# The first expert block's token rows are gathered from expert 0's ranks, ahead of the block table

## The diff under test

Expert 0 always owns the first block, so a token's place in that block is its rank in expert 0 (tokens of other experts are moved out of reach by `far`). VectorE forms a one-hot matrix from these ranks at once, TensorE multiplies it with the token numbers (`ids0`, one column), and VectorE writes `ids_first`, behind the counting of the blocks of each expert. GpSimd gathers the first rows by it without the copy of the column that it made before. On TensorE the turning of these rows now stands ahead of the product `ids` of all blocks and of the wait for the block table. ScalarE scales the turned rows and makes their high half, also ahead of its wait for the table; VectorE is left with the low half of the first block. Later blocks are handled as before.

```diff
-    plan += [(("rank",), "D"), (("ids",), "D")]
+    plan += [(("rank",), "D"), (("ids0",), "D"), (("ids",), "D")]
...
+            link(pool.tensor_copy(id16, token_id))
...
             pool.wait_ge(n2_out, ROWS_OUT)
+            pool.wait_ge(ids0_ok, 1)
+            pool.indirect_dma_start(xt, None, n2_dram, bass.IndirectOffsetOnAxis(ap=ids_first, axis=0),
+                                    bounds_check=N - 1, oob_is_err=False).then_inc(xt_in, 16)
             pool.wait_ge(ids_ok, 1)
-            fetch_tokens(ids_all[:, 1:2], 1)
             pool.wait_ge(routed, 1)
             blocks = pool.value_load(nblocks[0:1, 0:1], min_val=1, max_val=NB)
             pool.wait_ge(total_out, ROWS_OUT)
             pool.wait_ge(ht_ok, 1)
-            fetch_tokens(ids_all[:, 2:3], 2)
+            fetch_tokens(ids_all[:, 2:3], 1)
...
             for u in range(2, EARLY):
                 early_high(u)
+            act.wait_ge(xt_used, 1)
+            for k in range(KD):
+                ins = act.activation(turned[:, k, :], psum[:, 6 * BANK + k * BR:6 * BANK + (k + 1) * BR],
+                                     ACT.Identity, scale=cols[:, 2, k:k + 1], bias=cols[:, 3, k:k + 1])
+            ins.then_inc(turned_ok, 1)
+            act.wait_ge(turned_ok, 1)
+            act.activation(ht[0], turned, ACT.Copy).then_inc(hthi_ok, 1)
             act.wait_ge(routed, 1)
             act.sem_inc(hid_cp, 2)
...
-            expert_blocks(act, high_part, EARLY, tokens_high, block_steps, block_end)
+            expert_blocks(act, high_part, EARLY, None, block_steps, block_end)
...
+            dve.wait_ge(sel_ok, 2)
+            link(dve.tensor_scalar(far, sel[:, :, 0], -2.0 * NOWHERE, 2.0 * NOWHERE, ALU.mult, ALU.add))
             done(dve, ("rank",))
             emptied_by(("rank",), dve.tensor_copy(cum, v3(place(("rank",), (T + 1) * E, P), T + 1)))
             was_emptied(dve, ("rank",))
+            link(dve.tensor_tensor(spot0, cum[:, 0:T, 0], far, ALU.add))
+            for t in range(T):
+                ins = dve.tensor_scalar(row_hot0[:, t, :], iota128, spot0[:, t:t + 1], None, ALU.is_equal)
+            ins.then_inc(spots0_ok, 1)
...
             link(dve.tensor_scalar(base8, start, float(BR), None, ALU.mult))
+            done(dve, ("ids0",))
+            ins = dve.tensor_scalar(ids_first, place(("ids0",), 1), float(NOWHERE), None, ALU.add)
+            emptied_by(("ids0",), ins)
+            was_emptied(dve, ("ids0",))
+            dve.sem_inc(ids0_ok, 1)
             for t in range(T):
                 link(dve.tensor_tensor(cum[:, t, :], cum[:, t, :], base8, ALU.add))
...
-            def first_tokens(b):
-                turn_in(b)
-                tokens_low(b)
...
-            expert_blocks(dve, low_part, 2, first_tokens, block_steps, block_end)
+            expert_blocks(dve, low_part, 2, tokens_low, block_steps, block_end)
...
-            free(pe, ("ids",))
-            pe.wait_ge(spots_ok, 1)
-            for t in range(T):
-                ins = pe.matmul(place(("ids",), NB), row_hot[:, t, :], here16[:, t, :], start=(t == 0), stop=(t == T - 1))
+            free(pe, ("ids0",))
+            pe.wait_ge(spots0_ok, 1)
+            for t in range(T):
+                ins = pe.matmul(place(("ids0",), 1), row_hot0[:, t, :], id16[:, t:t + 1], start=(t == 0), stop=(t == T - 1))
             ins.then_inc(made, 1)
...
             turn_tokens(0)
+            free(pe, ("ids",))
+            pe.wait_ge(spots_ok, 1)
+            for t in range(T):
+                ins = pe.matmul(place(("ids",), NB), row_hot[:, t, :], here16[:, t, :], start=(t == 0), stop=(t == T - 1))
+            ins.then_inc(made, 1)
+
+
+            pe.wait_ge(routed, 1)
+            blocks = pe.value_load(nblocks[0:1, 0:1], min_val=1, max_val=NB)
```

More of the change, by code:

```diff
@@ L298, in gnn_moe_kernel @@
         ids_f = scratch(128, NB)
-        row_hot = v3(A(2, 0, T * 64, P).bitcast(F16), T)
+        id16 = scratch(P, (T + 1) // 2).bitcast(F16)[:, 0:T]
+        far, spot0 = scratch(P, T), scratch(P, T)
+        row_hot, row_hot0 = (v3(A(2, q * T * 64, T * 64, P).bitcast(F16), T) for q in range(2))
         b2_parts = T_[0:112, 3760:3760 + D // 2].bitcast(F16)
         ids_all = T_[:, 3760 + D // 2:3760 + D // 2 + NB + 3].bitcast(U32)
-        ids_now, ids_next = (T_[:, k:k + 1].bitcast(U32) for k in (3760 + D // 2 + NB + 3, 3760 + D // 2 + NB + 4))
-        assert KD * (N + 1) <= 3760 and 3760 + D // 2 + NB + 5 <= 4400
+        ids_now, ids_next, ids_first = (T_[:, 3760 + D // 2 + NB + k:3760 + D // 2 + NB + k + 1].bitcast(U32)
+                                        for k in (3, 4, 5))
+        assert KD * (N + 1) <= 3760 and 3760 + D // 2 + NB + 6 <= 4400
         b1_parts = T_[0:112, 4400:4400 + CW // 2].bitcast(F16)
@@ L348, in gnn_moe_kernel @@
         go = sem("go")
+        spots0_ok, ids0_ok = sem("spots0_ok"), sem("ids0_ok")
         spots_ok, ids_ok, ids_copied = sem("spots_ok"), sem("ids_ok"), sem("ids_copied")
@@ L412, in expert_blocks @@
             blocks = eng.value_load(nblocks[0:1, 0:1], min_val=1, max_val=NB)
-            first_tokens(0)
+            if first_tokens:
+                first_tokens(0)
             for u in range(converted, AHEAD * PER_STEP):
@@ L696, in _ @@
                 pool.sem_inc(go, 1)
-                fetch_rest(ids_all[:, bass.ds(b + 1, 1)], b * 2 + 3)
+                fetch_rest(ids_all[:, bass.ds(b + 1, 1)], b * 2 + 2)
                 pool.wait_ge(ht_ok, b + 2)
                 pool.sem_inc(go, 1)
-                fetch_tokens(ids_all[:, bass.ds(b + 3, 1)], b * 2 + 4)
+                fetch_tokens(ids_all[:, bass.ds(b + 3, 1)], b * 2 + 3)
             blocks = pool.value_load(nblocks[0:1, 0:1], min_val=1, max_val=NB)
@@ L1556, in _, with turn_tokens @@
             ins.then_inc(made, 1)
+            free(pe, ("ids0",))
[3 more added lines that the diff above has]
+            ins.then_inc(made, 1)
+            def turn_tokens(b):
+                pe.wait_ge(xt_in, b * 16 + 16)
+                for k in range(KD):
+                    ins = pe.transpose(psum[:, 6 * BANK + k * BR:6 * BANK + (k + 1) * BR],
+                                       xt[:, k * 128:(k + 1) * 128], ident)
+                ins.then_inc(xt_used, 1)
+            turn_tokens(0)
             free(pe, ("ids",))
@@ L1568, in _ @@
             pe.sem_inc(hid_used, C)
[L1570 to L1577, removed]
             pe.wait_ge(b1_ok, 3)
```

## The program it belongs to

```
h2 = layernorm(x) * ln2_g + ln2_b                # 625 x 768
gate_logits = h2 @ Wg                            # 625 x 8
w, sel = top_k(gate_logits, 1); w = softmax(w)   # one expert, so w = 1
hid = relu(h2 @ W1[e] + b1[e])                   # 768 -> 3072, e = sel of the token
y   = hid @ W2[e] + b2[e]                        # 3072 -> 768
out = x + y
```

## Baseline

| | before |
|---|---|
| median of 3 runs (lowest to highest) | 1158.85 us (1154.31 to 1162.18) |
| time of the profiled execution | 1158.79 us |
| its span in the trace | 1156.7 us |
| mean granted TensorE clock of the span | 0.957 |
| TensorE matmuls busy | 1051.2 us (91%) |
| VectorE busy | 743.6 us (64%) |
| ScalarE busy | 559.0 us (48%) |
| chain that ended last: TensorE, VectorE, DMA, ScalarE | 76%, 12%, 3%, 3% |
| a unit of expert weights, from issue to landing | 768.0 KB, 8.0 us |

### Profiler output for the unedited kernel

One profiled execution on the slowest core, in us unless ns is written; L12 is line 12 of the kernel. 1 busy time (PEld: TensorE's weight loads), 2 busy tenths in 40 slices (PEclk: granted clock), 3 DMA queues, 4 the chain that ended last, 5 costly groups with the idle time before them and its releaser, 6 DMA issues.

```text
span 1156.7 us, 19050 instructions
## 1 busy us (share of the span) xinstructions
PE 1051.2 (91%) x6176; PEld 658.3 (57%) x6177; DVE 743.6 (64%) x1327; ACT 559.0 (48%) x741; POOL 193.5 (17%) x182
## 2 busy tenths in 40 slices
PE   5998768999969699999989669999999999999997
PEld 3555457745746476556677525555555555555554
DVE  6677768793545554528988588971116988989511
ACT  2677556500331124428873446861116877878411
POOL 2000000092005513108000120201001210204000
PEclk9999979999979899997999679999999999999999
DMA  8300010021500830011012659991004999999300
GB/s 300 98 0 1 31 78 1 1 92 53 127 0 2 174 56 1 1 39 68 2 42 96 216 207 375 353 359 33 6 18 157 395 358 390 364 375 375 118 16 3
DMA packets 92144, 155.60 MB, mean 135 GB/s; under 512 B 36388, under 2 KB 36468, under 8 KB 92095
## 3 DMA queue, kind: packets, MB, share of 16 engines
q1 hardware_dynamic: 89694, 149.20, 37.2%
q0 software_dynamic: 2400, 5.77, 1.4%
HBM read 153.21 MB, written 7.77 MB: 139 GB/s over the span
## 4 chain that ended last, share of the span: by engine, by line
PE 76%; DVE 12%; issue 4%; DMA 3%; ACT 3%; DVEq 1%; POOL 1%; SPq 0%; ACTq 0%; POOLq 0%
PE psum L1397 32%; PE psum L1617 17%; PE psum L1592 16%; PE psum L1386 2%; PE psum L1434 2%; PE psum L1601 2%; DMA low<-in_x_dram 1%; DMA low<-in_L_ffn_W_dram 1%; DVE area L1267 1%; PE psum L1513 1%; PE psum L1588 1%; DVE low L1078 1%; DVE low L1079 1%; PE psum L1449 1%; ACT low L866 1%
## 5 line engine op out<-in xcount | busy, mean ns | idle before, releaser
L1267 DVE TENSOR_TENSOR area<-low,area 128x1536 f16<-128x1536 f32 x144 | 245.7, 1753 | 12.4 <-ACT area L911 11.9
L1397 PE MATMUL psum<-area,low 128*125 128x512 f16 (+4 forms) x1116 | 245.6, 381 | 4.6 <-DVE low L1254 2.6
L1592 PE MATMUL psum<-area,low 128*128 128x512 f16 x972 | 220.5, 381 | 0.0
L1617 PE MATMUL psum<-area,low 128*128 128x384 f16 x1296 | 219.2, 327 | 0.0
L911 ACT ACTIVATE area<-low 128x1536 f16<-128x1536 f32 x138 | 200.4, 1484 | 33.6 <-DMA low<-in_L_ffn_W_dram 27.1
L1397 PE MATMUL psum<-area 125*128 125x64 f16 (+10 forms) x1452 | 199.0, 291 | 8.2 <-DVE area L1238 3.7
L1397 PEld LDWEIGHTS psum<-area,low 128*125 128x125 f16 (+2 forms) x1116 | 143.4, 141 | 101.6 <-issue 60.7
L1617 PEld LDWEIGHTS psum<-area,low 128*128 128x128 f16 x1296 | 127.3, 98 | 80.6 <-issue 1.7
L1397 PEld LDWEIGHTS psum<-area 125*128 125x128 f16 (+3 forms) x1452 | 129.0, 124 | 61.8 <-issue 12.7
L1592 PEld LDWEIGHTS psum<-area,low 128*128 128x128 f16 x972 | 95.5, 98 | 113.7 <-issue 2.7
L922 ACT ACTIVATE low<-psum 128x512 f32<-128x512 f32 x54 | 31.9, 591 | 160.8 <-PE psum L1592 157.7
(11 more groups left out here) (223 smaller groups left out, 1204.9 us busy)
## 6 DMA issues: line engine op xcount, KB each, us to landing
low<-in_L_ffn_W_dram SPq DMA_DIRECT2D x144, 768.0 KB, 8.0
area<-in_L_gnn_W_dram SPq DMA_DIRECT2D x2, 3072.0 KB, 12.0
area<-in_L_gnn_Wr_dram SPq DMA_DIRECT2D x2, 3072.0 KB, 16.3
area<-in_L_ffn_Wv_dram SPq DMA_DIRECT2D x6, 384.0 KB, 6.4
area<-in_L_ffn_Wq_dram SPq DMA_DIRECT2D x6, 384.0 KB, 6.3
area<-in_L_ffn_Wk_dram SPq DMA_DIRECT2D x6, 384.0 KB, 6.8
area<-in_L_ffn_Wp_dram SPq DMA_DIRECT2D x2, 1152.0 KB, 7.2
low<-in_x_dram SPq DMA_DIRECT2D x5, 375.0 KB
```

Of the source, the lines that this page charges most:

```text
L1267: dve.tensor_tensor(low_, raw_view(u), high_, ALU.subtract).then_inc(low_ok, 1)
L1397: ins = pe.matmul(place(name)[0:parts, at:at + w], left(q), right(q)[:, at:at + w], start=(q == 0), stop=(q == k - 1))
L1592: ins = pe.matmul(psum[:, (c % 2) * BANK:(c % 2 + 1) * BANK], ht[x_][:, k, :], w1_s[c][w_][:, k, :], start=False, stop=(k == KD - 1 and x_ ...
L1617: ins = pe.matmul(psum[:, (4 + q) * BANK:(4 + q) * BANK + D // 2], hidT[c % 2][x_][:, j, :], w2_s[c][w_][:, j, q * D // 2:(q + 1) * D // 2 ...
```

## A guess before measuring

The prediction took the stretch between ranks and expert loop as latency-bound: 4.4 us from the gather minus 1.9 us given back is 2.5 us, taken as about 2 us, giving 1157.0 us, between 1153.0 and 1161.0.

## Measured

The changed kernel takes 1154.25 us (median of 20 runs, 1152.65 to 1158.78), the kernel before 1159.73 us (median of 20 runs, 1154.31 to 1163.95). The medians differ by 5.5 us.

What follows compares the result with a forecast made beforehand.

Steps and rivals of the forecast that it cites:

- the prediction's first step: Between ranks and expert loop: whatever moves VectorE's first low part (674.68 us) moves the rest of the kernel by the same amount.
- The gather: First rows' gather on GpSimd: issued near 661.5 us, landing near 664.8 us after 3.3 us again, 4.4 us earlier.
- the 0.5 us set aside for a meeting with the early weight loads: Gather meeting the tail of the early weight loads: some of the 2.5 us may be lost, so about 2 us taken.
- the rival in which it queues behind them and takes 7 us: Gather behind early weight loads: lands near 668.5 us, kernel ends about 1 us later, at 1160 us; no separate chance given.
- What is given back: From the rows' landing to VectorE's first low part: 7.4 us where it was 5.5 us, so 1.9 us lost.
- nothing but the first low part counts: Whole change: apart from moving VectorE's first low part, nothing else of it affects the kernel's time.

## Looking back

### Why the prediction was right in its direction and short in its size

The prediction said 2 us faster, at 1157.0 us within a range of 1153 to 1161 us; the kernel took 1154.25 us and became 4.9 us faster (3.5 to 6.3 us). So its 2 us lie below the interval of the gain. The range, made for the spread of the runs and wider than the effect, held all the same; that is no proof of the sum.

**Main cause.** VectorE's first low part of a weight unit in the loop, which frees a ring buffer and starts the stream of expert weights again, comes 3.3 us earlier, because the first rows land 4.4 us earlier and their scaling no longer stands between the block table and the low half. Counted from VectorE's copy of the ranks, an event just ahead of the change, it starts 17.8 and 17.6 us behind in two traces of the kernel before, 14.5 and 14.3 us in two of the changed one. The DMA engines lie idle until then (share 0.02 or less from 665 to 675 us in the trace of the kernel before), and the next weight load is issued as this low part ends (676.37 us there, 672.30 us in the changed kernel). When the first block's low half, and with it this low part, was put back by 3.9 us (the half written five times), with every other part of the change in place, the kernel took 1160.62 us, ratio to before 1.0004 (0.9993 to 1.0016), and the gain was gone. That the end hangs on this instruction was the prediction's first step, and the runs bear it out, with two limits. The same run also held back TensorE's first product and the next gather; that these do not count is read from the chains and was not isolated. The other limit is the clock, told below.

**The gather.** The prediction had the rows landing 4.4 us earlier. They land 7.96 us behind the start of the ranks' copy, before it was 12.37 us: 4.4 us. The gather took 3.22 us from issue to landing, before 3.29 us, so the 0.5 us set aside for a meeting with the early weight loads was not lost, and the rival in which it queues behind them and takes 7 us did not come about. It was hardly put to the test. The gather was issued at 660.75 us, and the share of the DMA engines was 1.03 up to 661.5 us and 0.83 up to 662.0 us, but 0.38 and less behind that. In the kernel before, on idle engines, its packets move only from about 1.9 us behind the issue. The gather is also small. GpSimd's queue (packets, MB, share) from 655 to 680 us in the kernel before, where its packets are this gather's alone, and from 660 to 664.2 us in the changed one:

```profile
q0 software_dynamic: 80, 0.02, 0.3%
```

```profile
q0 software_dynamic: 80, 0.02, 2.5%
```

A gather can take the time that the rival named where it meets the full stream: the second one, of 0.39 MB beside the restarting weight stream, took 6.5 to 8.4 us in the eight traces. The Trainium skill (DMA: Bandwidth & Descriptors, section Anatomy of one DMA) gives about 2.0 us plus the bytes at 436 GB/s for a DMA issued by GpSimd; for the 0.02 MB of the first gather an estimate from it is 2.05 us. The traces do not agree with it here: the first gather took 3.0 to 3.3 us in all eight, about 1 us more.

**What is given back.** This term was too large. The prediction had 7.4 us from the landing to the first low part; it was 6.55 us (663.97 to 670.52 us), against 5.4 us before. So 1.1 us were given back and not 1.9 us. The mis-sized term is mainly the product of the ids (which block position holds which token) behind the turning: 2.6 us were put down for turning, product and ids up to the start of the table's steps, and they took 2.0 us (663.97 to 665.99 us). In the rows the product starts (665.35 us) before the turning ends (665.55 us), and its one-hot inputs, ready at 663.88 us, cost no wait of their own. The table then took 2.75 us where 3.0 us were put down, and the load of the block count 0.90 us where 0.8 us were. With the product put ahead of the turning, VectorE's table ended 1.0 to 1.2 us sooner and the first low part came 0.6 to 0.8 us sooner in one trace, which shows that the giving back is real and where most of it sits.

Together these two steps make 4.4 - 1.1 = 3.3 us where the prediction took 2 us.

**What the prediction did not have.** It said that nothing but the first low part counts. Beyond it the traces show 1.4 to 1.5 us at TensorE's clock. The first block's second product follows a wait for weights. In both traces of the kernel before it starts at 1.2 GHz, and its 26 matmuls take 5.8 to 5.9 us; in both traces of the changed kernel the clock has stayed at 2.4 GHz, and they take 4.4 us. With the 3.3 us this makes 4.7 to 4.8 us, and the two pairs of traces differ by 4.7 to 4.8 us from the ranks to the end. Whether the clock falls is not fixed by where the first low part lies: with the low half written five times it came 18.3 us behind the ranks and the clock was kept, with the ids product put first it came 13.7 us behind and the clock was lost. The Trainium skill (TensorE: Matmul & The Clock Gate, Part 1) says that the number of matmuls that run at the lower clock after a kernel's start varies from run to run of the same kernel. In kind the two traces of the kernel before agree: the 24 matmuls of this product took 5.12 and 4.97 us. Why the clock falls in one trace and not in another stays open.

**How firm this share is.** It is seen in traces and was not isolated in time. Over all eight traces the length of TensorE's last wait for ScalarE ahead of this product does not sort the clock cleanly: 0.78, 1.08 and 1.53 us with the clock kept, 1.17, 1.26, 1.60, 1.87 and 2.41 us with it lost. The two shortest kept it and the three longest lost it, which is too little for a rule. The timed runs point the same way: the mean granted clock of the span is 0.960 in the median of 20 runs of the changed kernel and 0.957 in that of 29 runs of the kernel before. That is some 7 us less at half clock, an estimate from these two medians. In the first traces of both, 3.8 us of such time go because the clock rises 18.6 and not 22.4 us behind the ranks at the start of the first block, and 3.3 us because it is kept around the second product. So the changed kernel probably keeps the clock there in most of its runs, but in how many is open. The timed interval of 3.5 to 6.3 us holds the 4.7 us with the clock; the 3.3 us of the first low part alone lie just below it.

**The parts alone.** With the early gather kept and only the scaling given back to VectorE, the ratio to before was 0.9992 (0.9979 to 1.0005): the rows lie ready for 4 us until VectorE has finished the table. With only the scaling moved to ScalarE and the gather as before it was 1.0000 (0.9987 to 1.0013): 2.2 us on ScalarE stand where 2.0 us on VectorE stood. The gain comes from taking the scaling out from behind the table, which needs both.

### What to carry to other kernels

Where a table and a transfer both lead to one instruction, starting the transfer earlier gains little until the work behind it leaves the engine that writes the table; here each half alone gave nothing beyond its interval and both gave 4.9 us. Count such changes from a common event just ahead of them, since the traces had drifted by 0.8 us by then, and by 2.9 us between the two traces of the changed kernel. Here a delay of 3.9 us at the restart of a saturated weight stream cost 5.3 us at the end of the kernel (3.3 to 7.3 us), and what TensorE's clock did at the next wait made a difference of 1.4 to 2.8 us between traces.

### What the runs showed of the hardware

An indirect gather of 0.02 MB issued 1.3 us before a stream of 768 KB loads ran out (the engines' share fell to 0.38) took no longer (3.22 us) than one on idle DMA engines (3.29 us). The gather of the next block's rows, 0.39 MB, issued as the weight stream restarts, took 6.5 to 8.4 us, and over the eight traces it was longest where the chain's wait for weights was longest: 6.5 us with 7.52 us, 7.1 us with 8.29 us, 8.4 us with 9.57 us. Which of the two slows the other was not tested. The same 24 matmuls of 384 columns behind a wait for weights took 3.90 us at 2.4 GHz, and 4.97, 5.09, 5.12, 6.23 and 6.41 us where they began at 1.2 GHz, so the price of one lost clock varied between 1.1 and 2.5 us. Scaling six 128 x 128 tiles with a per-row factor and offset cost 2.0 us on VectorE and 2.2 us on ScalarE.
